# Finer steps in a two-chain interleave: more places to switch between attention and recurrence, and new orders of steps

### What does this kernel compute?

```python
# layers 0 to 2, each with its own projections, masks and norm
scores = q @ k.T * scale + mask          # per head, 128 x 128
out = softmax(scores) @ v                # exp(scores - max), divided by its sum
x = norm(out @ Wo + x)
# layer 3, per channel pair (h, d) of 32 heads with state of 8 x 8
s_t = w_t * s_(t-1) + k_t * v_t          # over the 128 tokens
y_t = r_t * (s_(t-1) + u * k_t * v_t)    # summed over the state, then group norm and gate
x = x + y @ Wo ; x = x + sigmoid(xr @ Wr) * (relu(xk @ Wk)**2 @ Wv)
```

### Which lines change?

The steps are made smaller in both chains and on all engines: TensorE can now change over after every score unit and before every product, VectorE after every maximum, ScalarE after every mask copy and exp, and between the two sequences of most copies, transposes and projections. The four strings are new, with more letters. No instruction of either chain is added or removed, apart from a pair of waits that stood twice; within a chain the order on each engine is as before. `attention(0)` and `layer3(7)`, which run alone, are the same.

```diff
 ORDER = {
-    "pe": "ALLALLALALALLALLALAAALAALAAAALALLAAAAAAAAALLAALAALALALALAALAAAAAAAAAAAL",
-    "act": "ALLALLALALALLLAAALAAAAAAALLLLALAAAAALLAAAAAAALLAAALALALLALAALAAAAAAAAAA",
-    "pool": "ALLLAALALLALAAALALLALLALLAALLAAAAALAAAALALALAALAALAAAAAAAAALLAAAAAAAAAL",
-    "dve": "LALLALALALALALAALAALLALLLAAAAAAALAALAAAALAALLAAALAAALLAAALLAAAAAAAAAALA",
+    "pe": "LAAAALALAAALALLALLALAALALAALALLLALLALAALLAALAAALAAAAAALAAAAAALAAALAAAAAAAAAAAAAAALAAAAAAAAAAAAALALAALLAAAAAALAAALAALAAAAAALAAAAAALAAALAAAAAAAAAAAAAAAA",
+    "act": "AAALALALAAAAALLALAAALLALLALLALAAAAAALLAAAAAAAALALALAAAAALAAAAAAAAAALAAAALAAAALLAAAAAALAALALAAAAAAAAAAALLAALAAAAAAAAAL",
+    "pool": "LLLALLLLALLLAALALAAALLLLLLLAAALAALALAALLAAAAAAAAALAALLAAAAAAAAAALLAAAAAAALLLAAAAA",
+    "dve": "ALLLAAALLLLALAAALAAALAAAAAAALLLLLALLLLAAAALLALAAAAAAAAAAAAAAAAAAAAAAALAAAAAAAAAALAALLALLAALALALLAALAALLALAAAAAAAAAAAAALAAAAALLAA",
 }
...
                             unit_pair(2 * (m % 2), c, n).then_inc(sem["max_scores"], 1)
                             if n % 4 == 3 or n == n_pairs - 1:
+                                yield
+                            else:
                                 yield
...
                         m = step * per_product
                         c, n = m // n_pairs, m % n_pairs
+                        yield -1
                         before_product(c, n)
                         pe.wait_ge(sem["exp_done"], at(j, "exp_done", base + m + per_product))
...
                     mm(PB[:, 6 + d % 2, :], SREP[:, d, :], flat(VT3[:, :, :, :]), start=True, stop=True).then_inc(sem["vd3"], 1)
                     if d % 2:
                         yield
+                    else:
+                        yield
-                pe.wait_ge(sem["a3"], at(j, "a3"))
-                pe.wait_ge(sem["ruk3"], at(j, "ruk3"))
-
                 pe.wait_ge(sem["a3"], at(j, "a3"))
                 pe.wait_ge(sem["ruk3"], at(j, "ruk3"))
...
                         act.wait_ge(seq[c]["packed_t"], at(j, "packed_t", 2 * (own.given["kt_sb", c])))
                         copy(two(KT[:, c, :, :]), h16(c)).then_inc(seq[c]["kt_sb"], 1)
+                        if c == 0:
+                            yield
...
                     exp_pair(AT1 + m)
                     if m % 2:
                         yield
+                    else:
+                        yield
...
                                            A3[:, d].rearrange("p c b t -> p (c b t)"), 0.0, ALU.mult, ALU.add).then_inc(sem["sc3"], 1)
                     if d % 2:
                         yield
+                    else:
+                        yield
```

More of the change, by code:

```diff
@@ L500, in attention @@
                 for m in attend(AT0, 4, lambda bank, c, n: l0_scores(bank, c, n, True), 1, l0_products, l0_before):
+                    if m < 0:
+                        yield
+                        continue
                     if m == 7:
@@ L590, in attention @@
                             [wcol("q2", n) for n in range(NC)]).then_inc(seq[c]["proj2"], 1)
+                    if c == 0:
+                        yield
                 yield
-                packed(3, "lo2", lambda c: QN2[:, c, :, :].rearrange("p a b -> p (a b)"), lambda c: KN2[:, c, :, :].rearrange("p a b -> p (a b)"))
+                yield from packed(3, "lo2", lambda c: QN2[:, c, :, :].rearrange("p a b -> p (a b)"), lambda c: KN2[:, c, :, :].rearrange("p a b -> p (a b)"))
                 yield
@@ L842, in attention @@
                     copy(V0[:, c, :, 0:HD0], v).then_inc(seq[c]["hi0"], 1)
+                    if c == 0:
+                        yield
                 yield
-                keys_turned()
+                yield from keys_turned()
+                yield
                 act.wait_ge(sem["opened"], at(j, "opened"))
                 set_mask_q(0)
+                yield
                 set_mask_q(1)
@@ L850, in attention @@
                     set_mask_q(m)
+                    if m < 5:
+                        yield
                 yield
@@ L856, in attention @@
                     set_mask(m, M0T)
+                    if m == 0:
+                        yield
                 yield
@@ L1101, in layer3 @@
                         yield
+                    elif k < 4:
+                        yield
                 yield
@@ L1252, in attention @@
                        ALU.subtract).then_inc(seq[c]["lo0"], 1)
+                    if c == 0:
+                        yield
                 yield
-                queries_turned()
+                yield from queries_turned()
                 yield
@@ L1259, in attention @@
                                                                                         4 * (n // 2):4 * (n // 2) + 4], P)
+                        if n < 3:
+                            yield
                     yield
                 split_in_three(NM[:, :, :], NR[:, :, :], lambda k: QN0[:, :, :, 24 + k])
+                yield
                 if not first:
@@ L1380, in attention @@
                         max_pair(AT2 + 2 * c + tg, NM[:, c, 8 * tg:8 * tg + 8].rearrange("p (k r) -> p r k", r=2), P)
+                        if tg == 0:
+                            yield
                     yield
@@ L1502, in layer3 @@
                 stt(two_seqs(GT[:, :]), two_seqs(GT[:, :]), 0.5, of_both("gnw"), ALU.mult, ALU.mult).then_inc(sem["dve3"], 1)
-                dve.wait_ge(sem["dve3"], own("dve3"))
+                gated = own("dve3")
+                yield
+                dve.wait_ge(sem["dve3"], gated)
                 dve.wait_ge(sem["d83"], at(j, "d83"))
@@ L1521, in layer3 @@
                 tt(X4[:, :, :], PB[:, 7, :].rearrange("p (b d) -> p b d", b=2), X3L[:, :, :], ALU.add).then_inc(sem["dve3"], 1)
-                dve.wait_ge(sem["dve3"], own("dve3"))
+                added = own("dve3")
+                yield
+                dve.wait_ge(sem["dve3"], added)
                 stats3(X4)
```

19 lines of the change are left out of this document (17 added, 2 removed).

### What does the profiler show before the change?

The page is one execution under the profiler, slowest core; times in us unless marked ns, Lnnn a source line. Parts: engine busy times, 40 slices in busy tenths (PEclk is TensorE's granted clock), DMA queues, the critical chain, the costliest instruction groups (busy, mean ns, idle before and its releaser), DMA issues. The chain is left out here.

```text
span 1517.4 us, 20457 instructions
## 1 busy us (share of the span) xinstructions
PE 1049.4 (69%) x8419; PEld 621.0 (41%) x8419; DVE 862.3 (57%) x1576; ACT 720.7 (47%) x1002; POOL 223.8 (15%) x316
## 2 busy tenths in 40 slices
PE   3657677577766778577785777767785777857674
PEld 2333444245433544245441554325442454415433
DVE  5372467654584366934576545844669345765353
ACT  2616465355625455264553556255552745535212
POOL 0020024001140012200140011400122001400120
PEclk9568879588887779688795988877796887959676
DMA  4000000000000000000000000000000000000000
GB/s 170 4 9 8 1 5 10 8 8 1 5 9 8 8 4 1 17 1 8 5 10 8 8 1 5 9 8 8 5 1 11 6 8 2 1 1 8 1 0 7
DMA packets 16883, 14.99 MB, mean 10 GB/s; under 512 B 6067, under 2 KB 15763, under 8 KB 16534
## 3 DMA queue, kind: packets, MB, share of 16 engines
q1 hardware_dynamic: 16790, 13.69, 2.9%
HBM read 11.59 MB, written 2.10 MB: 9 GB/s over the span
## 5 line engine op out<-in xcount | busy, mean ns | idle before, releaser
L1182 DVE TENSOR_REDUCE NM<-PB 128x4 f32<-128x1024 f32 (+1 forms) x224 | 258.4, 1216 | 40.7 <-PE PB L479 34.5
L792 ACT ACTIVATE PROB<-PB 128x1024 f32<-128x1024 f32 x224 | 217.2, 1024 | 52.1 <-PE PB L547 44.9
L538 PE MATMUL PB<-KT,QT 25*128 25x256 f16 x512 | 72.8, 386 | 105.5 <-DVE NM L1182 82.7
L1108 POOL TENSOR_TENSOR A<-A,RR 128x512 f32<-128x512 f32 x64 | 81.4, 1272 | 267.4 <-DVE A L1477 267.4
L1088 POOL TENSOR_TENSOR RSTD<-VE,NHALF 128x2 f32<-128x2 f32 x16 | 11.9, 746 | 733.6 <-DVE VE L1411 733.6
L1477 DVE TENSOR_TENSOR_SCAN A<-WS,A 128x512 f32<-128x512 f32 x64 | 104.4, 1632 | 2.2
L366 PE MATMUL PB<-IDH,QN 128*128 128x128 f16 x768 | 69.8, 254 | 44.4 <-DVE QN L1201 37.9
L771 ACT ACTIVATE QT<-PB 128x1024 f16<-128x1024 f16 x48 | 46.5, 1022 | 97.6 <-PE PB L366 97.6
L1212 DVE COPY OTT<-PB 128x1024 f32<-128x1024 f32 x16 | 19.6, 1225 | 127.6 <-PE PB L555 112.4
L555 PE MATMUL PB<-PROB,V 128*32 128x256 f32 x1024 | 81.7, 445 | 10.3 <-DVE EX L1336 9.9
L771 ACT ACTIVATE PB<-M 128x1024 f32<-128x1024 f32 x64 | 65.1, 1025 | 37.9 <-DVE NM L1182 24.8
(11 more groups left out here) (228 smaller groups left out, 2141.5 us busy)
## 6 DMA issues: line engine op xcount, KB each, us to landing
W<-in_wall SPq DMA_DIRECT2D x1, 2272.0 KB, 10.9
X<-in_x SPq DMA_DIRECT2D x8, 256.0 KB, 2.9
C<-in_ctx_in SPq DMA_DIRECT2D x8, 256.0 KB, 2.7
out_x<-OUT SPq DMA_DIRECT2D x8, 256.0 KB, 2.2
M<-in_mask SPq DMA_DIRECT2D x8, 128.0 KB, 2.1
W<-in_wall SPq DMA_DIRECT2D x1, 1024.0 KB, 7.5
W<-in_wall SPq DMA_DIRECT2D x1, 640.0 KB, 6.4
MXR<-in_mask SPq DMA_DIRECT2D x8, 64.0 KB, 3.3
```

What stands on the lines that cost most here:

```text
L538: last = mm(PB[:, bank + b, D * k:D * k + D], QT[rows_, c, 4 * a + tt, :], KT[rows_, c, tt:8:4, :], start=True, stop=True)
L792: act.activation(PROB[:, slot:slot + 2, :], PB[:, bank:bank + 2, :], ACT.Exp).then_inc(sem["exp_done"], 1)
L1108: tt(A3[:, d], A3[:, d], RR[:, :, :, :], ALU.mult).then_inc(sem["pr3"], 1)
L1182: dve.tensor_reduce(dst, PB[:, bank:bank + 2, :].rearrange("p b (h s) -> p b h s", s=width), X_AXIS, ALU.max, negate=True).then_inc(sem["m ...
```

### How long did it take before?

| | before |
|---|---|
| median of three runs | 1519.62 us (1517.81 to 1520.13) |
| the profiled execution, its own time | 1519.4 us |
| its span | 1517.4 us |
| granted TensorE clock, mean | 0.783 of full speed |
| TensorE matmul busy | 1049.4 us (69%) |
| VectorE busy | 862.3 us (57%) |
| ScalarE busy | 720.7 us (47%) |
| GpSimd busy | 223.8 us (15%) |
| VectorE maxima (line 1182), 224 of them | 258.4 us, 1216 ns each |
| ScalarE exp (line 792), 224 of them | 217.2 us, 1024 ns each |

### What happened to the run time?

Change in run time: -5.6%.

| | before | after |
|---|---|---|
| median | 1519.88 us (1517.81 to 1523.83, 4 runs) | 1435.97 us (1425.09 to 1441.64, 4 runs) |
| ratio | | 0.9436 (95% interval 0.9376 to 0.9497) |
| profiled execution, its own time | 1519.4 us | 1425.09 us, the fastest of the four |
| its span | 1517.4 us | 1423.1 us |
| granted TensorE clock, mean | 0.783 | 0.803 |

What follows compares the result with a forecast made beforehand. Two chains of dependent steps sharing in-order engines, TensorE closest to its limit, were taken to bound a round. A quarter of 26.3 us, about 6 us, over seven rounds: 1519.6 - 42 = 1478 us, range 1435 to 1522 us.

Steps and rivals of the forecast that it cites:

- no engine is full: In a round's stretch of 190 us TensorE multiplies for 136.9 us, VectorE works 112.8 and ScalarE 96.3.
- TensorE's gaps in the attention's unit loops: TensorE's idle time in these loops, 26.3 us a round in waits of at most 2.6 us, can take layer-3 work.
- a quarter of 26.3 us, about 6 us a round: Share of TensorE's unit-loop gaps taken as won by ready layer-3 work; over seven rounds 42 us.
- three waits in the loops: TensorE before scores, in 380 us: 26.7 us for a mask copy, 21.3 for a maximum, 8.2 for an exp.
- VectorE's wait for the products: VectorE stands 14.1 us before the copy of the products, where smaller steps let layer-3 work go ahead.
- The feared stall: A layer-3 step that isn't ready holds up the attention behind it: 4 us more a round, 28 us, giving 1548 us.

### Why was the prediction right in its direction and wrong in its size?

**What the change did.** The kernel became 84 us faster (1519.88 to 1435.97 us) with the same instructions, because pieces of layer 3 left the stretches in which their engine was holding up the attention and went into time in which that engine waited. In the profiled execution, the fastest of the four, a round became 13.0 us shorter, and TensorE's idle time in a round fell by nearly as much, from 50.3 to 37.8 us. It happened in two places of about equal worth:

- Layer 0. TensorE's decay, key and value projections went from behind the last score unit to between the units of the maximum loop. The loop took 14.8 us in place of 13.4, the stretch from the last maximum to the first exp 6.5 in place of 14.1. With the new order up to this exp and the old one behind it, the kernel took 1470.86 us, 49 less. That it was these projections is read from the timelines: moved by themselves, on top of the move told next, they made loop and stretch 2.7 us shorter and not 6.2. TensorE's idle time fell by 3.0 us a round, its busy time grew by 2.2 at a lower clock, and the kernel took 1470.01 us against 1471.49 without them.
- Layer 1. Seven VectorE operations on the recurrence's sums, 0.69 us each, went from ahead of and inside the maximum loop, where VectorE is busy without a gap, to behind it, where it waited. With only this move made in the old kernel, and ScalarE's square and root on these sums moved with it, the kernel took 1471.49 us, 48 less. That is 6.8 us a round: 4.5 in the two stages that VectorE holds up, 0.9 from a table load of ScalarE that no longer stands ahead of the first exp, 1.7 in a later stage that ran at a granted clock of 1.00 in place of 0.93, and 0.3 given back. It needs none of the new places to switch.

**The direction was right.** I reasoned that no engine is full, that nothing is added, and that TensorE's gaps in the attention's unit loops can take layer 3's matmuls. In layer 0's maximum loop this is what happened: TensorE's idle time there fell from 5.4 to 1.4 us. With the places inside the unit loops taken out of the new kernel it took 1498.05 us, and all of the loss was up to layer 1's first maximum. That is no clean price of the small steps: each large step stood at a mean place, and with layer 0 in the old order altogether the kernel took 1471.75 us.

**The step that failed is the size of the term: "a quarter of 26.3 us, about 6 us a round".** It measured 13.0 us in the profiled execution and about 12 by the medians, twice that, and the time of 1435.97 us came out just inside the range's low end of 1435, with 84 us where 42 were forecast. The quarter was a guess with no row behind it; that layer 0's half alone, 49 us, lies near the 42 is chance. Three things were wrong in the term.

- I counted only the idle time of three waits in the loops, 26.3 us of TensorE's 50.3 in a round. Over whole rounds these three fell by 8.4 us, from 25.6 to 17.2, and the rest of the 12.5 came from elsewhere, such as the 3.09 us in which TensorE waited for the queries behind layer 3's operations on VectorE. Of the 8.4, only the 6.0 in layer 0 are gaps that took layer-3 matmuls; the 2.3 before layer 1's scores went with the VectorE operations in that loop. I also took the row of the mask copies for first-pass scores alone, where 4.2 of its 10.8 us a round stand in the exps, and the old loops for closed to layer 3, where the old maximum loop of layer 0 already held 5.3 us of its matmuls, at fewer places.
- I treated a gap that is filled as time won by a share. What a filled gap is worth is what the moved piece cost at its old place, and there it held up the attention for its whole length: the stretch lost 7.6 us for about 7 us of layer 3's matmuls that left it (12.4 to 5.3), while they lengthened the loop by 1.4. The loops of all layers together became 2.0 us longer (78.1 to 80.1 us a round); all of the gain stands between them, but for the 2.0 us in layer 1's maxima.
- I looked for the gain in TensorE's row of waits and took VectorE, at 59% of a stretch, for an engine with room. In layer 1's maximum loop it has none: 16 maxima in 18.2 us, back to back. Half the gain was there, and it was a matter of order.

**VectorE's wait for the products was no part of it.** I named its 14.1 us as a place to be filled. It did fall to 7.1 us at most, but the stage it lies in, layer 1's exps, became longer (21.5 to 22.9 us): nothing was won by it.

**The feared stall was not seen.** I gave 28 us for steps that hold up the attention where they aren't ready. In the new kernel TensorE's idle time fell. With the same new order laid on the old, large steps the kernel took 1636.48 us, 116 more than before, but TensorE stood idle for only 1.8 us a round more; 15.3 of the 17.1 us are the same matmuls at a granted clock of 0.73 in place of 0.80. An order can cost much by way of the clock, which I had not put into the sum; whether its longer or other waits brought the clock down was not tested.

**What stays open.** By the medians the two halves save 97.6 us when each is measured alone, and 84 together. The clock takes the difference, as far as the traces show: in TensorE's idle time a round the halves save 6.1 and 6.3 us and the whole 12.5, and the profiled executions add up too (47.8 and 47.0 us against 94.3). The other three executions of the new kernel took 1433.66 to 1441.64 us at granted clocks of 0.792 to 0.797, against 1425.09 us at 0.803. No run set the clock, so this is not shown by experiment. It stays open, too, which of the steps that stand earlier up to layer 0's first exp are needed beside the three projections, and whether some order of the old, large steps could have won in layer 0 as well.

### What carries over to other kernels?

Cut the round of an interleaved kernel at landmarks of the longer chain and compare each stage with the same stage of that chain running alone. Where a stage is longer than alone, look in it for the engine that sets the pace and for the foreign piece on it. In the two places here such a piece cost about its whole duration where its engine set the pace (7.6 us for 7 us of matmuls; 4.5 us for 4.8 us on VectorE) and little where the engine waited (1.4 us). Split a round into TensorE's idle and busy time: the idle time shows what an order won, the busy time what the clock took or gave. Look at the engine that is full in a stage, not at the busiest of the whole span; and try a move of the order with the steps as they are before making the steps smaller, for here that gave half.

### What did the runs show of the hardware?

Rounds of the same instructions don't take the same time when they are granted another clock. Windows of three consecutive rounds of the new kernel (columns: window, its length, busy time of TensorE, its weight loads, VectorE, ScalarE and GpSimd, granted clock, DMA share, GB/s):

```profile
174.50:337.60 163.10, 125.20 (x1054) 74.64 (x1053) 106.13 (x194) 89.04 (x125) 27.52 (x39) 0.83 0.02 6
337.60:505.50 167.90, 130.55 (x1054) 77.18 (x1053) 105.76 (x193) 89.19 (x125) 27.57 (x39) 0.80 0.03 7
505.50:667.20 161.70, 123.84 (x1055) 73.50 (x1054) 106.16 (x194) 89.04 (x125) 27.59 (x39) 0.84 0.03 7
```

The same matmuls took 130.55 us at a mean clock of 0.80 and 123.84 us at 0.84, and the round followed: 167.9 and 161.7 us, with 37.4 and 37.9 us of idle time. In a single stage it can be more: in the kernel with both moves in the old order, the first stage of a round took 17.4 us at a granted clock of 1.00 and 25.1 us at 0.59, with the same 98 matmuls. In the kernel before, all seven rounds took 177.4 to 177.5 us. The four runs of the new kernel spread over 1425.09 to 1441.64 us, 1.2%, with clocks of 0.803, 0.793, 0.792 and 0.797, the fastest at the highest. The Trainium skill ("TensorE: Matmul & The Clock Gate", Part 1: The HAM clock gate) says that the gate's window runs freely and doesn't start with the kernel, so that the same kernel can be granted the full clock at different points; the spread agrees with it, though no row here shows the window. The same section puts the penalty of the ramp to the full clock at under 1% of a typical kernel's span. That figure can't be carried over to this kernel, whose clock falls and rises in every round: these rounds are 3.8% apart, and the four runs 1.2%.

The programs of `attention(0)` are the same in all runs, and yet its stage before layer 2's first maximum took 22.1 us in some (the kernel before, at a granted clock of 0.85) and 19.6 in others (the new kernel, at 1.00).
